# Softmax and norms of a local-attention transformer on TensorE and GpSimd, and a shift vector as a 129th column

## The edit

The row minima are now negated and kept in float32r; TensorE adds them to the scores in PSUM by two products with an identity, so that one exponential over both banks does for the four, without bias and without accumulated sums. VectorE sums the probabilities instead. The Newton step of the norms moves from three VectorE instructions to four on GpSimd, and GpSimd scales queries and keys in one product of 512 columns, where VectorE scaled the queries and GpSimd the keys. The six one-column products of the FFN shift go: the shift vector is copied into column 129 of the normalised tile, the first pair product of each layer is 129 columns wide, and the fold reads the results between the pair products and the Gelu. The table of times that sets the orders is a new one. Dummy products (`keep_warm`) are added in the last FFN and in the two norms before it.

```diff
-LAYER_TIME = 974
+LAYER_TIME = 923
 TIMETABLE = {
...
@@ tensor
+            def add_minima(N, given):
+                if N == 0:
+                    pe.wait_ge(ident_ready, 1)
+                pe.wait_ge(mins_ready, N + 1)
+                for hh in range(2):
+                    mm = pe.matmul(r_bank[hh].rearrange("p (c k) -> p c k", c=2), t.ident_r[:, :],
+                                   t.mn[:, N % 2, 2 * hh:2 * hh + 2].unsqueeze(2).broadcast_to([P, 2, P]),
+                                   start=False, stop=True, skip_group_check=True)
+                mm.then_inc(mins_added, 1)
...
-            def project_shift(d, given):
-                wf = t.wf[d % WEIGHT_SLOTS]
...
-                for i in range(2 * FFC):
-                    mm = pe.matmul(shift_bank[:, i:i + 1], wf[:, i * P:(i + 1) * P], ffn_vector(d, 1), start=True, stop=True,
-                                   skip_group_check=True)
-                mm.then_inc(shift_filled, 1)
...
             def pairs(u, given):
+                width = P + 1 if u % TILES == 0 else P
+                pe.wait_ge(shift_copied, u // TILES + 1)
...
-                        mm = pe.matmul(pair_banks[x][i], wf[:, w0:w0 + P], t.xn[:, :], start=True, stop=True, skip_group_check=True)
+                        mm = pe.matmul(pair_places[x][i][:, 0:width], wf[:, w0:w0 + P], t.xn[:, 0:width], start=True, stop=True, skip_group_check=True)
@@ scalar
             def exps(N, given):
-                act.wait_ge(mins_ready, N + 1)
+                act.wait_ge(mins_added, N + 1)
                 after(act, p_turned, N - 1)
-                after(act, recip_ready, N - 1)
-                for x in range(4):
-                    hh, c = divmod(x, 2)
-                    ins = act.activation(t.pr[:, N % 2, x, :], r_bank[hh][:, c * P:(c + 1) * P], ACT.Exp, scale=-1.0,
-                                         bias=t.mn[:, N % 2, x:x + 1], accum_out=t.ps[:, N % 2, x:x + 1])
-                ins.then_inc(exps_done, 1)
+                after(act, probs_summed, N - 1)
+                act.activation(t.pr[:, N % 2, :, :].rearrange("p (h c) k -> p h (c k)", h=2), g.ps[:, 2:4, 0:SEQ],
+                               ACT.Exp, scale=-1.0).then_inc(exps_done, 1)
...
+                if u % TILES == 0:
+                    act.wait_ge(g.part_loaded["ffn"][u // TILES % WEIGHT_SLOTS], loaded(u // TILES))
+                    act.activation(t.xn[:, P:P + 1], ffn_vector(u // TILES, 1), ACT.Copy).then_inc(shift_copied, 1)
@@ gpsimd
-            def normalise_keys(N, given):
+            def refine(N, given):
+                r, n2, w = t.rn[:, N % 2, :], t.n2[:, N % 2, :], t.nw[:, N % 2, :]
+                pool.wait_ge(guess, N + 1)
+                pool.tensor_tensor(w, r, r, ALU.mult).then_inc(refined, 1)
+                pool.wait_ge(refined, 3 * N + 1)
+                pool.tensor_tensor(w, w, n2, ALU.mult).then_inc(refined, 1)
+                pool.wait_ge(refined, 3 * N + 2)
+                pool.tensor_scalar(w, w, -0.5, 1.5, ALU.mult, ALU.add).then_inc(refined, 1)
+                pool.wait_ge(refined, 3 * N + 3)
+                pool.tensor_tensor(r, r, w, ALU.mult).then_inc(rn_ready, 1)
+            def normalise(N, given):
                 pool.wait_ge(rn_ready, N + 1)
                 pool.wait_ge(rotated, N + 1)
-                k = t.qk[:, N % 2, GQ:].rearrange("p (h k) -> p h k", k=LHD)
-                pool.tensor_tensor(k, k, t.rn[:, N % 2, 4:].unsqueeze(2).broadcast_to([P, 4, LHD]), ALU.mult).then_inc(k_normed, 1)
+                qk = t.qk[:, N % 2, :].rearrange("p (h k) -> p h k", k=LHD)
+                pool.tensor_tensor(qk, qk, t.rn[:, N % 2, :].unsqueeze(2).broadcast_to([P, 8, LHD]), ALU.mult).then_inc(normed, 1)
@@ vector
-            def refine(N, given):
-                dve.scalar_tensor_tensor(out=w, in0=r, scalar=-0.5, in1=r, op0=ALU.mult, op1=ALU.mult).then_inc(refined, 1)
-                dve.tensor_tensor(w, w, n2, ALU.mult).then_inc(refined, 1)
-                dve.scalar_tensor_tensor(out=r, in0=w, scalar=1.5, in1=r, op0=ALU.add, op1=ALU.mult).then_inc(rn_ready, 1)
-            def normalise_queries(N, given):
...
             def minima(N, given):
-                                  g.ps[:, 2:4, 0:SEQ].rearrange("p h (c k) -> p h c k", c=2), AX.X, ALU.min).then_inc(mins_ready, 1)
+                                  g.ps[:, 2:4, 0:SEQ].rearrange("p h (c k) -> p h c k", c=2), AX.X, ALU.min, negate=True).then_inc(mins_ready, 1)
+            def sum_probs(N, given):
+                dve.wait_ge(exps_done, N + 1)
+                after(dve, recip_ready, N - 1)
+                dve.tensor_reduce(t.ps[:, N % 2, :], t.pr[:, N % 2, :, :], AX.X, ALU.add).then_inc(probs_summed, 1)
...
             def fold_shift(d, given):
-                dve.wait_ge(shift_filled, d + 1)
-                dve.tensor_tensor(t.fb[:, d % 2, :], shift_bank, t.wf[d % WEIGHT_SLOTS][:, D_VEC + 2:D_VEC + 2 + 2 * FFC],
-                                  ALU.add).then_inc(folded, 1)
+                dve.wait_ge(pair_filled, 4 * d + 2)
+                for x in (1, 0):
+                    biases = t.wf[d % WEIGHT_SLOTS][:, D_VEC + 2 + x * FFC:D_VEC + 2 + (x + 1) * FFC]
+                    dve.tensor_tensor(t.fb[:, d % 2, x, :], shift_banks[x], biases, ALU.add).then_inc(folded, 1)
...
-                norm(g.x[:, :], to_y, sides=[weights])
-                norm(g.y[:, :], to_y, "eps3", scale=g.vec("gamma"), shift=g.vec("beta"))
+                norm(g.x[:, :], to_y, sides=[weights], warm=(2, 4))
+                norm(g.y[:, :], to_y, "eps3", scale=g.vec("gamma"), shift=g.vec("beta"), warm=(3, 4))
```

More of the change, by code:

```diff
@@ L1023, in _ @@
         def _(pe):
+            keep_warm(g, pe, 2)
             for i, side in enumerate((high, low)):
@@ L1027, in _ @@
             mm.then_inc(turned, 1)
+            keep_warm(g, pe, 1)
             pe.wait_ge(largest, 1)
             pe.matmul(everywhere, g.f("ones")[0:1, :], size[:, :], start=True, stop=True).then_inc(spread, 1)
+            keep_warm(g, pe, 2)
             pe.wait_ge(clipped, 1)
@@ new lines @@
+    "gather": (-162, -64, 24, 103, 299, 397, 485, 564),
+    "project": (455, 514, 619, 674, 844, 948, 982, 1059),
+    "values": (474, 571, 656, 796, 954, 1044, 1150, 1266),
+    "make_tables": (530, 531),
+    "rotate": (534, 598, 769, 849, 930, 1061, 1151, 1249),
+    "reload_qkv": (96, 557),
+    "rope": (557, 619, 673, 807, 928, 981, 1087, 1144),
+    "square": (562, 693, 760, 839, 937, 1053, 1084, 1186),
+    "refine": (564, 651, 775, 868, 975, 1075, 1153, 1258),
+    "sum_squares": (582, 628, 762, 822, 980, 1005, 1138, 1220),
@@ new lines @@
+    "normalise": (585, 668, 848, 915, 981, 1117, 1218, 1281),
+    "copy_values": (619, 699, 749, 933, 1022, 1094, 1160, 1251),
+    "turn": (635, 689, 798, 908, 984, 1079, 1212, 1346),
+    "norms": (662, 703, 781, 855, 1006, 1063, 1111, 1228),
+    "rows": (671, 783, 906, 967, 1058, 1192, 1290, 1349),
+    "copy_turned": (706, 818, 895, 960, 1074, 1113, 1231, 1412),
+    "add_minima": (746, 830, 939, 1032, 1124, 1257, 1319, 1374),
+    "minima": (768, 863, 977, 1018, 1141, 1219, 1324, 1415),
@@ new lines @@
+    "sum_probs": (816, 908, 986, 1124, 1199, 1251, 1362, 1452),
+    "reciprocals": (821, 911, 987, 1131, 1201, 1296, 1368, 1467),
+    "exps": (829, 872, 975, 1083, 1135, 1235, 1393, 1430),
+    "turn_probs": (841, 955, 1042, 1135, 1265, 1339, 1377, 1390),
+    "reload_wo": (382, 843),
+    "normalise_probs": (859, 919, 1049, 1150, 1233, 1318, 1320, 1358),
+    "copy_probs": (916, 1038, 1095, 1159, 1280, 1407, 1438, 1508),
+    "sum_values": (938, 979, 1080, 1208, 1292, 1362, 1381, 1469),
+    "copy_out": (955, 1067, 1129, 1204, 1347, 1452, 1468, 1597),
@@ L1088 @@
+    "project_back": (1004, 1062, 1229, 1240, 1347, 1388, 1484, 1485),
+    "reload_ffn": (612, 1073),
+    "add_attention": (1235, 1588),
+    "ffn_square": (1268, 1658),
+    "center": (1277, 1574),
+    "inverse_root": (1285, 1698),
+    "mean_square": (1291, 1596),
+    "pairs": (1348, 1704),
+    "scale": (1351, 1735),
+    "down": (1372, 1750),
+    "fold_shift": (1377,),
+    "gates": (1399, 1749),
+    "gelus": (1414, 1773),
+    "update": (1426, 1804),
 }
@@ L1125, in __init__ @@
         self.vm = sb("l_vm", [P, INNER], F32)
-        self.mn, self.ps, self.rs = (sb(n, [P, 2, 4], F32) for n in ("l_mn", "l_ps", "l_rs"))
+        self.mn, self.ident_r = sb("l_mn", [P, 2, 4], F32R), sb("l_ident_r", [P, P], F32R)
+        self.ps, self.rs = (sb(n, [P, 2, 4], F32) for n in ("l_ps", "l_rs"))
         self.o = sb("l_o", [P, 2, 2, P], F32)
-        self.fsq, self.frs, self.xn = (sb(n, [P, P], F32) for n in ("f_sq", "f_rs", "f_xn"))
-        self.fb = sb("l_fb", [P, 2, 2 * FFC], F32)
+        self.fsq, self.frs = (sb(n, [P, P], F32) for n in ("f_sq", "f_rs"))
+        self.xn, self.fb = sb("f_xn", [P, P + 1], F32), sb("l_fb", [P, 2, 2, FFC], F32)
         self.gl, self.h = sb("f_gl", [P, FFC, P], F32), sb("f_h", [P, FFC, P], F32)
@@ L1159, in local_transformer @@
```

(72 more changed lines are left out.)

## What the kernel has to compute

```python
def local_attention(q, k, v):            # windows of 32, each looks one window back
    ...
    sim = jnp.einsum('bhwie,bhwje->bhwij', bq, bk2) * QK_SCALE
    sim = jnp.where(mask, -jnp.finfo(sim.dtype).max, sim)
    attn = jax.nn.softmax(sim, -1)
    out = jnp.einsum('bhwij,bhwje->bhwie', attn, bv2)

def attn_layer(x, Wqkv, qs, ksc, Wo):    # 16 heads of 64
    q, k, v = jnp.split(x @ Wqkv, 3, -1)
    q = l2norm(q) * qs                   # t / max(|t|, 1e-12), per head
    k = l2norm(k) * ksc
    q = q * cos * scale + rotate_half(q) * sin * scale
    k = k * cos * inv + rotate_half(k) * sin * inv
    ...
    return out @ Wo

def ffn_layer(x, g, bln, W1, b1, W2, b2):
    xn = (x - mu) / jnp.sqrt(var + 1e-05) * g + bln
    a, gate = jnp.split(xn @ W1 + b1, 2, -1)
    return a * jax.nn.gelu(gate, approximate=False) @ W2 + b2

for i in range(6):
    x = attn_layer(shift_tokens(x), ...) + x
    x = ffn_layer(shift_tokens(x), ...) + x
```

## The kernel as it stood

| | |
|---|---|
| time, median of 3 runs | 510.32 us (508.11 to 511.96) |
| the profiled execution's time | 511.58 us |
| its span, slowest core | 508.9 us (all cores 501.8 to 508.9) |
| PE busy | 422.7 us (83%) |
| ACT busy | 328.4 us (65%) |
| DVE busy | 319.9 us (63%) |
| POOL busy | 154.2 us (30%) |
| granted TensorE clock, slowest core | 0.942 |

### One profiled run, no edit

One profiled execution on the slowest core, in us unless ns is written; L12 is line 12 of the kernel. 1 busy time (PEld: TensorE's weight loads), 2 busy tenths in 40 slices (PEclk: granted clock), 3 DMA queues, 4 the chain that ended last, 5 costly groups with the idle time before them and its releaser, 6 DMA issues. The chain is left out here.

```text
span 508.9 us, 12380 instructions; the slowest of 8 cores (501.8 to 508.9 us)
## 1 busy us (share of the span) xinstructions
PE 422.7 (83%) x4480; PEld 292.7 (58%) x4480; DVE 319.9 (63%) x845; ACT 328.4 (65%) x981; POOL 154.2 (30%) x175
## 2 busy tenths in 40 slices
PE   8796589898988898889879897996799788866973
PEld 3365356666675676567656665675446554743651
DVE  2762688578858785888488758852263537454642
ACT  2543268978896988789878878895234245644430
POOL 1010157544644473447254734640000000000000
PEclk9798789999999999999999999999599999988895
DMA  5897000411041103121211100010000000000000
GB/s 148 279 285 229 1 1 22 147 43 48 23 146 43 59 23 136 43 60 43 115 44 58 32 2 2 12 33 1 1 1 1 3 0 1 3 1 1 3 1 10
DMA packets 9227, 26.75 MB, mean 53 GB/s; under 512 B 1872, under 2 KB 5712, under 8 KB 8272
## 3 DMA queue, kind: packets, MB, share of 16 engines
q1 hardware_dynamic: 8592, 25.02, 15.7%
q10 hardware_dynamic: 576, 0.96, 0.7%
HBM read 22.69 MB, written 0.13 MB: 45 GB/s over the span
## 5 line engine op out<-in xcount | busy, mean ns | idle before, releaser
L1475 POOL TENSOR_TENSOR scratch<-scratch,l_rs 128x512 f32<-128x512 f32 x48 | 52.8, 1099 | 94.4 <-DVE l_rs L1528 94.4
L1463 POOL TENSOR_TENSOR scratch<-scratch 128x512 f32<-128x512 f32 x48 | 60.8, 1267 | 36.4 <-DVE scratch L1493 36.4
L1409 ACT ACTIVATE scratch<-banks,l_mn 128x128 f32<-128x128 f32 x192 | 67.6, 366 | 2.2 <-DVE l_mn L1522 1.5
L1248 PE MATMUL banks<-l_wa,l_y 128*128 128x512 f32 x96 | 54.8, 654 | 4.8 <-ACT scratch L1380 2.7
L760 DVE TENSOR_REDUCE x_mrow<-banks 128x2 f32<-128x512 f32 x64 | 40.5, 684 | 9.2 <-PE banks L631 8.6
L741 ACT ACTIVATE scratch<-banks 128x512 f32<-128x512 f32 x48 | 24.8, 603 | 31.7 <-PE banks L649 18.0
L1490 DVE TENSOR_TENSOR scratch<-banks,l_tab 128x512 f32<-128x512 f32 x48 | 33.1, 690 | 13.6 <-PE banks L1248 12.7
L1470 POOL TENSOR_TENSOR scratch<-scratch,l_rn 128x256 f32<-128x256 f32 x48 | 30.8, 641 | 34.7 <-DVE l_rn L1512 34.7
L1409 ACT ACTIVATION_READ_ACCUMULATOR scratch<-banks,l_mn 128x1 f32 x192 | 39.5, 206 | 0.0
L1265 PE MATMUL banks<-cf,scratch 128*128 128x128 f32 x192 | 29.7, 277 | 11.3 <-issue 11.3
L752 POOL TENSOR_SCALAR x<-x,gbo 128x256 f32<-128x256 f32 x2 | 1.8, 924 | 117.6 <-DVE gbo L795 117.6
(11 more groups left out here) (212 smaller groups left out, 928.9 us busy)
## 6 DMA issues: line engine op xcount, KB each, us to landing
l_wa<-in_wa SPq DMA_DIRECT2D x6, 1536.0 KB, 7.1
l_wf<-in_wf SPq DMA_DIRECT2D x6, 580.5 KB, 3.6
l_wa<-in_wa SPq DMA_DIRECT2D x6, 512.0 KB, 3.5
w<-in_w SPq DMA_DIRECT2D x1, 2752.0 KB, 13.7
l_vm<-scratch SPq DMA_DIRECT2D x24, 96.0 KB, 2.0
l_qkscale<-in_qkscale SPq DMA_DIRECT2D x1, 768.0 KB, 17.3
l_vm<-scratch SPq DMA_DIRECT2D x24, 32.0 KB, 1.9
cf<-in_cf ACTq DMA_DIRECT2D x1, 448.0 KB, 10.2
```

The source lines that it names most:

```text
L1248: pe.matmul(qk_bank, t.y[:, tile * P:(tile + 1) * P], weights(d)[:, n * BANK:(n + 1) * BANK], start=True, stop=True).then_inc(projected, 1)
L1409: ins = act.activation(t.pr[:, N % 2, x, :], r_bank[hh][:, c * P:(c + 1) * P], ACT.Exp, scale=-1.0, bias=t.mn[:, N % 2, x:x + 1], accum_ou ...
L1463: pool.tensor_tensor(qk, ta, tb, ALU.add).then_inc(rotated, 1)
L1475: pool.tensor_tensor(p, p, t.rs[:, N % 2, :].unsqueeze(2).broadcast_to([P, 4, P]), ALU.mult).then_inc(p_normed, 1)
```

## Forecast, written ahead of the run

With ScalarE relieved, TensorE was taken as the bound: 1.5 us less a layer, 9 us in six, plus perhaps 1 us from dummy products, together 10 us off 510. Forecast 500 us, 492 to 508 in 8 of 10 cases.

## Timing with the edit

Faster: a run takes 3.2% less time than it did.

The changed kernel takes 494.23 us (median of 4 runs, 492.34 to 496.21) against 510.14 us of the kernel before on the same chip: ratio 0.9681, 95% interval 0.9641 to 0.9722, about 16 us less.

A forecast was written before the change was run, and what follows sets the result against it.

The forecast's parts named there:

- VectorE's relief: Local transformer: VectorE gains a reduction of about 0.68 us and loses Newton step and queries' product, taken as slightly more.
- 80 us of ScalarE's work: Softmax steps: one exponential of 0.61 us for four totalling 2.28 us, 1.67 us less in each of 48 steps.
- under 60%: Local transformer: ScalarE's busy share was to fall from near-full to this, by 80 us less work.
- The gain of a layer: Local transformer: 46.5 us a layer, 1.5 us less, 9 us in six layers.
- The adding products: Softmax steps: two more products on TensorE, 0.39 us a step, 3.1 us a layer.
- The layer of 48 us: Local transformer: eighty exponentials in 120 us are 20 steps, 6.0 us a step, eight steps a layer.
- The 6%: Local transformer: TensorE's idle share expected to fall from 12.5% to about this, not to nothing.
- ScalarE "out of the way": Local transformer: ScalarE taken from near-full to under 60% busy, leaving TensorE as the bound.
- The extra hop over TensorE: Softmax: with GpSimd's longer chain keeps TensorE's idle share at 12.5%, 522 us; slower by over 1% had chance 0.08.
- The shift column: FFN shift: TensorE loses the 12 one-column records, 1.4 us a layer.
- the dummy products: Near the kernel's end, where the granted clock averaged 0.89 over the last 149 us: may give 1 us.

## Afterwards

### Why the prediction was right, and where its terms were off

The forecast was 500 us, between 492 and 508, with ScalarE's four exponentials becoming one as the cause. Measured were 494.23 us. The direction held, and so did the cause, the one exponential; how it acts, and the size of several terms, did not.

**The main cause.** Four exponentials of a softmax step became one, and the stage went from 1.50 us on ScalarE to 0.60. That frees ScalarE sooner for its next copies, and the two PSUM banks of the scores sooner for the next step's products. TensorE, which takes its instructions in a fixed order and stands at whatever isn't ready, stands less: it was busy 105.4 of 120 us in the local transformer and is now busy 114.4. What shows that the one exponential is needed for the gain, and gains by itself: splitting the exponential again into four, with everything else of the change kept, gave 511.06 us, ratio 0.9995 (0.9969 to 1.0020) to the kernel before; and one exponential in the otherwise unchanged kernel before, with the row minimum as bias and the row sums left out, gave 500.73 us, ratio 0.9826 (0.9753 to 0.9898). The softmax as a whole does not finish sooner: from the end of the row minima GpSimd's last product starts after 3.40 us instead of 2.50. VectorE's relief, forecast as slight and measured as 18 us of busy time (319.9 to 301.7), is not the cause either: it stayed where the exponential was split again, and nothing was gained.

**"80 us of ScalarE's work" was twice too much.** The sum added the mean durations of exponential and accumulator read, 4 x (366 + 205) = 2.28 us. The timeline shows that each record overlaps the next: the second exponential starts 0.36 us after the first, and the stage takes 1.50 us, so that one exponential of 0.60 us saves 43 us in 48 steps, not 80. ScalarE's busy time fell by 35.7 us in all, and its share of the 120 us from 85% to 78%, not under 60%. The Trainium skill's page "ScalarE: Activation LUTs", section "What ACT_TABLE_LOAD costs", states that back-to-back ACTIVATEs overlap by about 93 ns, and that a bias by pointer adds about 93 ns to one. These traces agree: the accumulator read starts 0.11 us before the exponential ahead of it ends (199.92 against 200.03), the next exponential 0.09 us before that read ends (200.02 against 200.11), and 128 columns took 366 ns with the bias vector and 281 without.

**The gain of a layer was too small.** Forecast were 1.5 us a layer, 9 us in six; the pitch fell by 2.9 us, from 48.5 to 45.6. The forecast took TensorE's work up by 1.7 us a layer and its idle share down from 12.5% to about 6%. The idle share came down further, from 12.2% to 4.7% of the 120 us, and TensorE's busy time a layer rose from 43.0 to 43.5 us only. The adding products do take 0.48 us a step, where 0.39 was forecast. But the records of consecutive products overlap, and TensorE comes to rest 54 times in the local transformer's products instead of 73: with overlaps counted once, all products that both kernels have fell from 257.2 to 248.6 us in the six layers, a little in nearly every stage. The layer of 48 us that the sum started from was also half a microsecond short. The 6% was set and not worked out from a wait, so it is in part luck that the time came within 6 us of the forecast.

**ScalarE "out of the way" was the wrong picture.** It was never so full that its sum of work set the layer. A copy of 0.58 us a step put into its queue behind the exponential's signal lengthened the layers by 4.9 us; the split exponential, 0.54 us a step ahead of the signal, by 15.7. So most of the effect hangs on when the exponential signals, the lesser part on the queue. TensorE's next scores wait for that signal, as they need the banks: they start within 0.16 us of the exponential's end in 13 of 47 steps of the changed kernel, in 19 with the split exponential (511.06 us), and in 25 with the whole old softmax in the new order (521.70 us). That the banks, and not VectorE's sum of the probabilities, carry the effect is what these traces point to; no run shows it alone. The extra hop over TensorE, feared for a slower end, delays the exponential by 0.56 us after the minima (0.74 against 0.18, medians), less than the 0.90 us that it is shorter.

**The order of the stages was left out.** The sum treated the new table as something that lets the gain through. With the new operations it mattered more than any term of the sum: all new operations in the old order, with the new stages put beside the old ones, took 541.65 us, and all old operations in the new order 550.68. In the first TensorE waited 9.8 us of 120 at the transposes for the norms on GpSimd. In the places that were tried each order suited only its own operations, and either half of the change alone lost more than the whole wins.

**The shift column was counted, and is worth a few microseconds.** The forecast took 1.4 us a layer off TensorE. With the six products back the kernel took 501.29 us, and a layer was 0.7 us longer: about half of their 1.35 us, where TensorE is 95% busy. On TensorE the column itself is nearly free, 283 ns for 129 columns against 281 for 128.

**What the dummy products gave was not isolated.** Forecast was 1 us. From the last update of the local transformer to the last VectorE instruction the median over the eight cores went from 146.8 to 145.9 us, but one core of the changed kernel took 139.4. The last product of the program is an example; kernel before, at a granted clock of 0.50, the lower level of 1.2 GHz, after TensorE had been busy 2.9 of the 6 us from 494 to 500 (start, duration):

```profile
504.67 1.22 PE L1031 MATMUL banks<-q_x,q_w 128*128 128x256 f32 x2 [1.17 <-DVE q_x L1015]
```

The same product of the changed kernel, at a granted clock of 1.00, after TensorE, with dummy products, had been busy 5.7 of the 6 us from 477 to 483:

```profile
487.64 0.70 PE L1034 MATMUL banks<-q_x,q_w 128*128 128x256 f32 x2 [0.63 <-DVE q_x L1015]
```

Seven of the eight cores show this; on the eighth the product still ran at the lower level. No run changed the dummy products alone, so their share of the 0.9 us is not shown.

**Open.** What the move of the norms to GpSimd does by itself was not run. The runs show only that it works in the new order, with GpSimd busy 29 of 40 us, and that it holds TensorE up in the old one.

### What to carry to other kernels

Where several engines are 75 to 90% busy in a fixed order, ask which stage's end the others wait for, not which engine's sum is the largest: here 0.54 us a step ahead of a signal lengthened the layers three times as much as 0.58 us behind it. Price a run of short instructions by the first start and last end in the timeline, not by count times mean duration. When stages get other durations or other engines, remake the order with them: new operations in the old order, or old ones in the new, lost 5.6% and 7.7% here, although the single exponential by itself gained 1.7% in the old order.

### What the runs showed that was not expected

- Busy shares and time came apart: with four exponentials in the changed kernel ScalarE was busy 97.1 of 120 us and TensorE 109.2, against 102.2 and 105.4 before, and the time was the same, 511.06 us.
- The old softmax, with less work for TensorE and VectorE, was 27 us slower in the new order than the new one (521.70 against 494.23).
- GpSimd's product of 512 columns with a broadcast factor takes 1.04 us, less than twice the 0.64 us of the product of 256 columns that it replaces (30.8 us for 48 in the kernel before), so the queries cost GpSimd 0.4 us a step there.
